# Three additions of a recurrence's side work moved from VectorE to TensorE and ScalarE, with one drive moved from GpSimd to VectorE

**Profiler page.** One profiled execution on the slowest core, in us unless ns is written; L12 is line 12 of the kernel. 1 busy time (PEld: TensorE's weight loads), 2 busy tenths in 40 slices (PEclk: granted clock), 3 DMA queues, 4 the chain that ended last, 5 costly groups with the idle time before them and its releaser, 6 DMA issues. The chain is left out here.

```text
span 1314.4 us, 19724 instructions
## 1 busy us (share of the span) xinstructions
PE 1033.0 (79%) x6240; PEld 735.3 (56%) x6240; DVE 1158.5 (88%) x1692; ACT 853.6 (65%) x1525; POOL 1103.0 (84%) x803
## 2 busy tenths in 40 slices
PE   5899999779577777877778777787777877775688
PEld 3666666657345555554555545555455554553466
DVE  4999999888279898898988989889898898989788
ACT  3544444377567766778667686676867768665395
POOL 5888878688188988989889898898988989879696
PEclk9999999979877888989889898898988989888889
DMA  4000000000131303113031130311303213030002
GB/s 179 1 1 0 0 0 0 0 1 1 50 150 75 137 1 138 65 74 137 1 138 67 72 137 1 138 72 66 137 1 137 79 60 137 2 137 1 1 33 97
DMA packets 17911, 82.98 MB, mean 63 GB/s; under 512 B 3872, under 2 KB 4640, under 8 KB 9504
## 3 DMA queue, kind: packets, MB, share of 16 engines
q1 hardware_dynamic: 17824, 81.90, 15.8%
HBM read 77.17 MB, written 4.72 MB: 62 GB/s over the span
## 5 line engine op out<-in xcount | busy, mean ns | idle before, releaser
L981 DVE TENSOR_TENSOR_SCAN mamba_states<-mamba_decay,mamba_states 128x512 f32<-128x512 f32 x512 | 591.2, 1205 | 45.9 <-ACT mamba_decay L1278 43.1
L923 POOL TENSOR_TENSOR mamba_states<-mamba_states,mamba_b_all 128x1024 f32<-128x1024 f32 x192 | 451.5, 2367 | 73.5 <-DVE mamba_states L981 73.4
L1278 ACT ACTIVATE mamba_decay<-mamba_delta,mamba_a_neg 128x510 f32<-128x510 f32 x512 | 345.4, 686 | 145.4 <-DVE mamba_states L981 145.1
L917 POOL TENSOR_TENSOR mamba_states<-mamba_dx,mamba_b_all 128x1024 f32<-128x1024 f32 x112 | 264.8, 2386 | 10.4 <-PE mamba_ps_st L1095 10.4
L1027 PE MATMUL mamba_ps_y<-ident,mamba_states 128*128 128x128 f32 x1536 | 209.3, 282 | 40.0 <-POOL mamba_states L923 40.0
L1027 PEld LDWEIGHTS mamba_ps_y<-ident,mamba_states 128*128 128x128 f32 x1536 | 174.1, 145 | 82.3 <-POOL mamba_states L923 54.3
L969 DVE TENSOR_TENSOR mamba_states<-mamba_ps_dx,mamba_b_all 128x1024 f32<-128x1024 f32 x144 | 173.4, 1204 | 3.1 <-ACT mamba_ps_dx L1259 3.1
L1095 PE MATMUL mamba_ps_st<-ident,mamba_states 128*128 128x128 f32 x512 | 87.6, 299 | 89.3 <-ACT mamba_lifted_st L1270 89.3
L625 PE MATMUL att_ps_sum<-att_kv,att_triangle 128*128 128x288 f32 x512 | 142.2, 410 | 18.0 <-POOL att_kv L495 17.2
L495 POOL TENSOR_TENSOR att_kv<-att_qk,att_v_one 128x1152 f32<-128x1152 f32 x64 | 137.7, 2172 | 9.0 <-DVE att_qk L538 7.7
L1095 PEld LDWEIGHTS mamba_ps_st<-ident,mamba_states 128*128 128x128 f32 x512 | 66.3, 155 | 105.6 <-issue 104.1
(11 more groups left out here) (135 smaller groups left out, 1803.1 us busy)
## 6 DMA issues: line engine op xcount, KB each, us to landing
mamba_b_all<-b_rows SPq DMA_DIRECT2D x64, 1024.0 KB, 8.3
mamba_b_diag<-b_rows SPq DMA_DIRECT2D x64, 64.0 KB, 9.7
out_x<-x_res SPq DMA_DIRECT2D x16, 256.0 KB, 2.0
x_res<-in_x SPq DMA_DIRECT2D x1, 3584.0 KB, 13.7
x_res<-in_x SPq DMA_DIRECT2D x1, 512.0 KB, 4.1
conv_w<-in_conv_w SPq DMA_DIRECT2D x1, 512.0 KB, 4.3
b_rows<-mamba_b_t SPq DMA_DIRECT2D x16, 32.0 KB, 1.6
w_in<-in_W_in SPq DMA_DIRECT2D x1, 256.0 KB, 9.5
```

What stands on the lines that cost most here:

```text
L917: nc.gpsimd.tensor_tensor(pair(k), dx[:, u % 2, h, :].unsqueeze(1).broadcast_to([P, GS, UC]), b_all[:, u % 2, GS * j:GS * (j + 1), :], ALU ...
L923: nc.gpsimd.tensor_tensor(states[:, k % NSC], states[:, k % NSC], b_all[:, u % 2, GS * j:GS * (j + 1), :], ALU.mult).then_inc(read_out, 1)
L981: nc.vector.tensor_tensor_scan(flat, decay[:, n % ND].rearrange("p s t -> p (s t)"), flat, 0.0, ALU.mult, ALU.add).then_inc(scanned, 1)
L1278: nc.scalar.activation(decay[:, n % ND, :, 1:SEQ], seqs(delta[:, u % 2, h, :])[:, :, 1:SEQ], ACT.Exp, scale=a_neg[:, h, GS * j + g:GS * j ...
```

**Timings so far.**

- median of 3: 1316.38 us (1316.05 to 1317.76)
- the profiled execution's own time, and its span: 1316.13 us, 1314.4 us
- busy share of the span: VectorE, GpSimd, TensorE, ScalarE: 88%, 84%, 79%, 65%
- busy in the window 744 to 806 us: VectorE, GpSimd, TensorE, ScalarE: 57.81, 56.72, 49.99, 45.87 us of 62
- granted TensorE clock in that window: 0.92
- scans in the window 620 to 860 us: 143 (32 make a unit)
- GpSimd idle before reads in that window, waiting for scans: 22.5 us
- ScalarE idle before exps in that window, waiting for scans: 38.0 us

**Task.**

```python
xc, z = split(x @ W_in)                      # 256 channels each
xc = silu(causal_conv4(xc) + conv_b)
B_ssm = (xc @ W_xproj)[..., 16:]             # 16 states
delta = softplus(xc @ W_dt + b_dt)
dx = delta * xc
for t in range(256):                         # per channel and state
    s = exp(delta[t] * A) * s + dx[t][:, None] * B_ssm[t][None, :]
    y[t] = (s * B_ssm[t]).sum(states) + Dp * xc[t]
out = x + (y * silu(z)) @ W_out
```

**Change tried.** VectorE loses three additions per unit. For delta, TensorE adds `ln(1 + exp(-|v|))` onto `relu(v)` in PSUM with an identity product, and ScalarE copies the sum to SBUF, for each half. For the output, TensorE first puts the residual into the bank with an identity product, accumulates the product with W_out onto it, and ScalarE copies the bank back to the residual. The product for B is issued in pass 3 and not 4. The drive of pass 5 is computed on VectorE (ahead of the scans of pass 3) and not on GpSimd. Some other pieces of side work stand one pass later than before.

```diff
--- before.py
+++ after.py
@@ -772,8 +772,8 @@
     NG = len(GROUPS)
     READS = tuple(k for k in range(NI) if k not in QUAD_OF)
     NPR = len(READS)
-    POOL_DRIVES = (0, 1, 4, 5, 8, 9, 12)
-    POOL_PLAN = {0: (4,), 1: (5,), 6: (8, 9), 8: (12,), 14: (NI, NI + 1)}
+    POOL_DRIVES = (0, 1, 4, 8, 9, 12)
+    POOL_PLAN = {0: (4,), 6: (8, 9), 8: (12,), 14: (NI, NI + 1)}
     DVE_DRIVES = tuple(k for k in range(NI) if k not in POOL_DRIVES)
     NPD, NVD = len(POOL_DRIVES), len(DVE_DRIVES)
     FIRST_HALF = sum(k < NJ for k in DVE_DRIVES)
@@ -830,11 +830,12 @@
         b_chunk = [m.sem(f"b_chunk{c}") for c in range(CHUNKS)]
 
...
@@ -937,7 +938,7 @@
                         mask_b(u)
                     if k == 4 and u + 2 < NU:
                         front.gpsimd_rstd(pool, u + 2)
-                    if k == 10 and u + 1 < NU:
+                    if k == 11 and u + 1 < NU:
                         take_dx(u + 1)
                     if k in READS:
                         read(u, k)
@@ -955,12 +956,6 @@
                 op = nc.vector.tensor_tensor(w_tap[:, t, :], w_in[:, 0:DI * P], conv_w[:, t, :], ALU.mult)
             op.then_inc(w_tap_ready, 1)
 
-            def take_delta(u, h):
-                bank = (bank_b, bank_a)[h]
-                dve.wait_ge(dt_ln, DI * u + h + 1)
-                nc.vector.tensor_tensor(delta[:, u % 2, h, :], bank[:], dt_ln1p[:, h, :],
-                                        ALU.add).then_inc(delta_ready, 1)
-
             def drive(u, k):
                 h, j = divmod(k, NJ)
                 dve.wait_ge(dx_copied, DI * u + h + 1)
@@ -989,12 +984,6 @@
                 after(dve, y_turned, DI * u + h)
                 nc.vector.tensor_tensor(y_gated[:], ps_y[:], z_gate[:, u % NZ, h, :], ALU.mult).then_inc(y_taken, 1)
 
-            def add_out(u):
-                dve.wait_ge(out_ready, u + 1)
-                nc.vector.tensor_tensor(x_res[:, u, :], bank_b[:], x_res[:, u, :], ALU.add).then_inc(x_ready, 1)
-
-            take_delta(0, 0)
-            take_delta(0, 1)
             for u in range(NU):
                 nxt = u + 1 < NU
                 for k in range(NI):
@@ -1009,14 +998,7 @@
                     scan(u, k)
                     if k == 3 and u + 2 < NU:
                         front.vector_stats(dve, u + 2)
-                    if k == 6 and nxt:
-                        take_delta(u + 1, 0)
-                    if k == 8 and nxt:
-                        take_delta(u + 1, 1)
-                    if k == 10 and u > 0:
-                        add_out(u - 1)
             take_y(NU - 1, 1)
-            add_out(NU - 1)
 
         @block.tensor
         def _(pe):
@@ -1069,6 +1051,12 @@
                     op = mm(bank[:], w_dt[:, i, h * P:(h + 1) * P], xc[:, u % 2, i, :], i == 0, i == DI - 1)
                 op.then_inc(sem, 1)
 
+            def sum_delta(u, h):
+
+                bank = (bank_b, bank_a)[h]
+                pe.wait_ge(dt_ln, DI * u + h + 1)
+                add(bank[:], consts["ident"][:], dt_ln1p[:, h, :], stop=True).then_inc(delta_summed, 1)
+
             def skip_term(u, h):
 
                 after(pe, y_taken, DI * u + h)
@@ -1121,10 +1109,11 @@
 
             def project_out(u):
                 pe.wait_ge(y_copied, DI * (u + 1))
+                add(bank_b[:], consts["ident"][:], x_res[:, u, :], start=True)
                 for j in range(TU):
                     for h in range(DI):
-                        op = mm(bank_b[:, j * P:(j + 1) * P], y_t[:, h, j * P:(j + 1) * P], w_out[:, h, :],
-                                h == 0, h == DI - 1)
+                        op = add(bank_b[:, j * P:(j + 1) * P], y_t[:, h, j * P:(j + 1) * P], w_out[:, h, :],
+                                 stop=h == DI - 1)
                 op.then_inc(out_ready, 1)
 
             transpose(0)
@@ -1137,6 +1126,8 @@
             b_matrix(0)
             dt_matrix(0, 0)
             dt_matrix(0, 1)
+            sum_delta(0, 0)
+            sum_delta(0, 1)
             transpose(1)
             z_matrix(1, 0)
             z_matrix(1, 1)
@@ -1158,19 +1149,23 @@
                         total(v, j)
                     if k == 0 and nxt:
                         conv(u + 1, 1, (2, 3))
-                    if k == 4 and nxt:
+                    if k == 3 and nxt:
                         b_matrix(u + 1)
                     if k == 4 and nxt:
                         dt_matrix(u + 1, 0)
                     if k == 6 and nxt:
                         dt_matrix(u + 1, 1)
-                    if k == 7 and u > 0:
+                    if k == 7 and nxt:
+                        sum_delta(u + 1, 0)
+                    if k == 9 and nxt:
+                        sum_delta(u + 1, 1)
+                    if k == 8 and u > 0:
                         turn_y(u - 1, 1)
-                    if k == 9 and u > 0:
+                    if k == 10 and u > 0:
                         project_out(u - 1)
-                    if k == 10 and nxt2:
+                    if k == 11 and nxt2:
                         transpose(u + 2)
-                    if k == 12 and nxt2:
+                    if k == 13 and nxt2:
                         z_matrix(u + 2, 0)
                     if k == 13:
                         turn_y(u, 0)
@@ -1245,13 +1240,23 @@
 
                 bank, ready = ((bank_b, dt0_ready), (bank_a, dt1_ready))[h]
                 act.wait_ge(ready, u + 1)
-                after(act, delta_ready, DI * (u - 1) + h + 1)
+                after(act, delta_summed, DI * (u - 1) + h + 1)
                 nc.scalar.activation(dt_ln1p[:, h, :], bank[:], ACT.Abs, bias=b_dt[:, h:h + 1]).then_inc(dt_abs, 1)
                 act.wait_ge(dt_abs, DI * u + h + 1)
                 nc.scalar.activation(bank[:], bank[:], ACT.Relu, bias=b_dt[:, h:h + 1]).then_inc(dt_relu, 1)
                 nc.scalar.activation(dt_ln1p[:, h, :], dt_ln1p[:, h, :], ACT.Exp, scale=-1.0).then_inc(dt_exp, 1)
                 act.wait_ge(dt_exp, DI * u + h + 1)
                 nc.scalar.activation(dt_ln1p[:, h, :], dt_ln1p[:, h, :], ACT.Ln, bias=1.0).then_inc(dt_ln, 1)
+
+            def copy_delta(u, h):
+
+                bank = (bank_b, bank_a)[h]
+                act.wait_ge(delta_summed, DI * u + h + 1)
+                nc.scalar.copy(delta[:, u % 2, h, :], bank[:]).then_inc(delta_ready, 1)
+
+            def copy_out(u):
+                act.wait_ge(out_ready, u + 1)
+                nc.scalar.copy(x_res[:, u, :], bank_b[:]).then_inc(x_ready, 1)
 
             def copy_dx(u, h):
                 act.wait_ge(dx_ready, u + 1)
@@ -1287,6 +1292,8 @@
             take_b(0)
             softplus_dt(0, 0)
             softplus_dt(0, 1)
+            copy_delta(0, 0)
+            copy_delta(0, 1)
             exps(0, 0, 0)
             exps(0, 0, 1)
             copy_dx(0, 0)
@@ -1316,13 +1323,19 @@
                         copy_dx(u, 1)
                     if k == 7 and nxt:
                         softplus_dt(u + 1, 1)
-                    if k == 8 and u > 0:
+                    if k == 8 and nxt:
+                        copy_delta(u + 1, 0)
+                    if k == 9 and u > 0:
                         copy_y(u - 1, 1)
+                    if k == 10 and nxt:
+                        copy_delta(u + 1, 1)
+                    if k == 12 and u > 0:
+                        copy_out(u - 1)
                     if k == 9 and nxt2:
                         front.scalar_normalise(act, u + 2)
-                    if k == 11 and nxt2:
+                    if k == 12 and nxt2:
                         copy_xt(u + 2)
-                    if k == 13 and nxt2:
+                    if k == 14 and nxt2:
                         copy_z(u + 2, 0)
                     if k == 13:
                         copy_y(u, 0)
@@ -1333,6 +1346,7 @@
             for t in range(max(0, NI - LIFTED[-1] - 3), TU):
                 copy_lift(NU - 1, NQ - 1, t)
             copy_y(NU - 1, 1)
+            copy_out(NU - 1)
 
 
 def load_later_weights(sp, ffn_w, mamba_w, d):
```

More of the change, by code:

```diff
@@ L832, in mamba_layer @@
         (xt_ready, z0_ready, z1_ready, z0_copied, z1_copied, c0_ready, c1_ready, xc_ready, gate_ready,
-         bm_ready, dt0_ready, dt1_ready, dt_abs, dt_relu, dt_exp, dt_ln, delta_ready, dx_ready,
+         bm_ready, dt0_ready, dt1_ready, dt_abs, dt_relu, dt_exp, dt_ln, delta_summed, delta_ready,
+         dx_ready,
          dx_copied, y_taken, y_turned, y_copied, out_ready, x_ready) = (m.sem(n) for n in (
@@ L836, in mamba_layer @@
              "gate_ready", "bm_ready", "dt0_ready", "dt1_ready", "dt_abs", "dt_relu", "dt_exp", "dt_ln",
-             "delta_ready", "dx_ready", "dx_copied", "y_taken", "y_turned", "y_copied", "out_ready",
+             "delta_summed", "delta_ready", "dx_ready", "dx_copied", "y_taken", "y_turned", "y_copied", "out_ready",
              "x_ready"))
```

**Outcome.** Run time went down by 4.9%.

The changed kernel took 1251.14 us (median of 4 runs, 1250.22 to 1253.41) against 1316.22 us before; the ratio is 0.9506, with a 95% interval of 0.9490 to 0.9523. The profiled span went from 1314.4 to 1248.9 us. The forecast was 1280 us, with 1254 as its lower bound.

The account below looks back on a forecast made before the run. VectorE was taken to bound the recurrence. Of 0.8 us less work plus 3.7 us of waits per unit (68 us over 15 units), 2.4 us per unit or 36 us was counted, giving 1280 us, range 1254 to 1308.

Parts of the forecast that it names:

- What bounds the kernel: In the recurrence VectorE sets the pace, busy 50.1 us per unit of 53.7 us; GpSimd is close behind with 49.1.
- The full sum of 4.5 us per unit: Per unit, 0.8 us less VectorE work plus 3.7 us of VectorE waits that could vanish; 68 us over 15 units.
- Counting on 2.4 of the 4.5 us: Only 2.4 us per unit, or 36 us, expected, given a nearly full GpSimd, added TensorE products and added ScalarE copies.
- The cause of the late product for B: ScalarE stands 3.08 us per unit before the copy of B, its product coming late on TensorE behind the skip term.
- The additions off VectorE: Two additions for delta and one for the output leave VectorE, taking 2.0 us per unit off its work.
- The drive of pass 5 as cover for ScalarE: The new drive in VectorE's pass 3 adds 1.2 us there and gives ScalarE cover while silu runs.
- The way to end slower: Copies of delta and output wait for a late TensorE, stalling each unit 5 us: about 1324 us; chance of slower 0.08.

**Why the prediction found the waits but halved their worth.**

**What bounds the kernel: right.** VectorE was said to set the pace. After the change it is busy 591.86 of the 600 us from 500 to 1100 us, before it was busy 555.14. The main cause of the gain is that it waits less for ScalarE, because the product for B comes one pass earlier. The unit was taken as 53.7 us, from a count of scans in a window that cut units at both ends; read from the same event in two units running it was 54.6 us.

**The full sum of 4.5 us per unit: right, though its two terms were each off by 0.3 us.** The forecast added 0.8 us less work on VectorE and 3.7 us of waits that could vanish. The unit went from 54.6 to 50.1 us, by 4.5 us. By parts over 16 units, VectorE's busy time fell by 17.1 us (1.1 per unit) and its waits for decays and the logarithm by 53.7 us (3.4 per unit), from 64.1 to 10.4 us. The early product alone left 20.3 us of these waits.

**Counting on 2.4 of the 4.5 us: this step failed.** Nearly half of the sum was struck off for three reasons (GpSimd nearly full, three more identity products on TensorE, three more copies on ScalarE), and none of them cost what was set aside. GpSimd did not become the limit (busy 565.31 of 600 us). TensorE's three more identity products, each of two matmuls (mean 594 ns in `bank_b`, and 965 ns for the one in `bank_a`, which runs soon after a new idle stretch of TensorE, described below), hardly made ScalarE wait: of the copies of delta two waited, 1.0 us in all, and of the copies of the output only the last, 5.4 us in the tail. ScalarE, with three more copies per unit, kept VectorE waiting for decays for 10.4 us in the whole recurrence, not more but less than the 43.1 us before. With the discount the forecast was 1280 us; the undiscounted sum of the same rows, 4.5 us over 15 units, was 68 us, and the kernel gained 65 us. The range, too, ended at 1254 us, above the 1248 us that the full sum gives. The discount had no row behind it that showed a wait to come. That the early product alone gives 1279.7 us, so near the forecast of 1280 us, is chance: the forecast was for the whole change.

**The cause of the late product for B: half right.** The forecast said that it came late because it stood behind the skip term on TensorE. Its move by one pass is the main cause of the outcome: alone it took the kernel from 1316.7 to 1279.7 us, and undone in the changed kernel it gave 1306.9 us in place of 1251.1 us. But the place is only part of why. TensorE stood idle for 4.47 us in each unit while ScalarE computed silu, the granted clock in the stretch after it averaged 0.70, and the skip term (1.74 us) and the product for B (2.63 us) ran slow; with the product in that stretch the granted clock stayed at 1.00 there and they took 1.06 and 1.89 us. When the stretch was filled by computing the product once more without using it, and the real product stayed where it was, the kernel before went to 1288.7 us (28 of the 37 us of the early product) and the changed kernel with the late product from 1306.9 to 1276.9 us (30 of its 56 us). The forecast did not look at the clock.

The Trainium skill, in "TensorE: Matmul & The Clock Gate", section "Loop structure matters more than you think", says that a long wait for DMA between matmuls lets TensorE go cold. Here the wait was for ScalarE, and this trace agrees as to its effect, with a granted clock of 0.70 after 4.47 us of idle time. The same page, in Part 1, advises to take the penalty of the ramp as less than 1% of a typical kernel's span. In this kernel the low clock comes back in every unit, and the measurement decides: a filler whose result nobody uses brings 2.0% in the kernel before (ratio 0.9797). The slow products stand in a chain on which ScalarE waits, and VectorE behind it: with the filler ScalarE's wait before the copies of B fell from 47.5 to 21.9 us and VectorE's for decays from 43.1 to 18.3 us.

**The additions off VectorE: right in what they weigh, but only part of it shows in the time.** The forecast had 2.0 us of VectorE's work per unit for them, 32 us over 16 units. With the product for B late and the drive unmoved they bring, together with the later places of the side work, 8.7 us (1316.7 to 1308.1), as VectorE's waits for decays rise from 43.1 to 78.0 us. With the product early, putting all three back took the kernel from 1251.1 to 1266.6 us, 15 us: VectorE then works 28.0 us more, and 10.2 us of that only fill its waits for decays.

**The drive of pass 5 as cover for ScalarE: right in kind, worth nothing on balance.** It lowers VectorE's waits for decays from 21.7 to 10.4 us and adds 17.1 us to its work; with the drive back on GpSimd the kernel took 1246.95 us in place of 1251.14 us. The intervals of the two just overlap, so the drive brought nothing and may have cost 4 us.

**The way to end slower**, ScalarE's copies waiting for a late TensorE, did not occur. The wait went the other way: TensorE stood 48.2 us in all, up to 3.4 us at a time, for the copy of delta to free `bank_b`. In the 3.6 us behind three such stretches the granted clock was 0.50, 0.53 and 0.67, and VectorE was busy all through them. So no loss shows, though no run takes these stretches away.

The whole as a chain of kernels, each with one part more (ratio to the kernel before, measured beside it):

| | time | ratio |
|---|---|---|
| product for B one pass earlier | 1279.7 us | 0.9721 |
| and the drive of pass 5 on VectorE, side work one pass later | 1266.6 us | 0.9603 |
| and the output's addition on TensorE | 1259.1 us | 0.9553 |
| and the delta additions on TensorE (the whole change) | 1251.1 us | 0.9506 |

In the second step VectorE's waits for the logarithm fall from 13.6 to 2.6 us and those for the output product from 13.2 to 5.7 us, all of it at the very end. The drive by itself brought nothing in the changed kernel, so these 13 us are likely those of the later places, but that is not shown: no run has them alone, and which of them does it was not tried. The share of the additions depends on the drive as well: with the drive left on GpSimd, the additions and the later places together took the kernel with the early product from 1279.7 to 1246.95 us.

**What to carry to other kernels.**

Where a chain runs through several engines and each works through its list in order, look first for the one wait at its head: one product moved by one pass brought 37 us alone, while taking three operations off the busiest engine (with some side work placed later) brought 9 us as long as that wait stood; once it was gone, the three operations alone were worth 15 us. When a sum of waits is read from rows and each has the same cause, take it whole, and strike off only what a row shows. And look for idle stretches on TensorE ahead of work that others wait for: moving a useful product into one of 4.47 us here shortened the products behind it as well. An idle stretch of 3.44 us whose slow products nobody on the busiest engine waited for, as the change made one, showed no such cost.

**What the runs showed of the hardware.**

Extra products that nobody uses made the kernel faster: two of 512 columns per unit (four matmuls in the trace, about 1.9 us of TensorE) took 27.6 us off the kernel before and 30.0 us off the changed kernel with the late product. In these traces TensorE's granted clock averaged 0.70 in the 5.6 us after an idle stretch of 4.47 us, and was 1.00 after the same stretch was broken into 0.92 and 1.66 us of idle time by 1.89 us of products. From 500 to 1100 us, most of the recurrence, it rose from 0.91 to 0.96 with the change, and the mean of one matmul of the skip term fell from 411 to 285 ns.

```profile
L1027 PE MATMUL mamba_ps_y<-mamba_d_diag,mamba_xc 128*128 128x128 f32 x256 | 60.0, 411 | 38.8 <-DVE mamba_y_gated L990 38.8
```

```profile
L1009 PE MATMUL mamba_ps_y<-mamba_d_diag,mamba_xc 128*128 128x128 f32 x256 | 35.9, 285 | 2.4 <-DVE mamba_y_gated L985 2.4
```

These two groups, before and after (busy us, mean ns, idle before), also show another idle stretch: before, TensorE stood 38.8 us in all for the gating of y ahead of the skip term, after, 2.4 us. After one such wait of 2.55 us, with shorter idle stretches ahead of it, the granted clock was 0.50 (628.10 to 631.00 us) and the eight matmuls of the skip term took 2.07 us. With the filler alone, which leaves these waits as they are (39.6 us), the mean fell to 320 ns, so the stretch of 4.47 us accounts for most of the fall; that the rest comes from the waits for the gating was not tried by itself.
